# Grouping the 32-bit turns of an attention loop: one run of 16 in the second half, one run of four between the merges

### What does this kernel compute?

```python
def attention(x, ctx, Wq, Wk, Wv, Wo, bo):
    q = (x @ Wq).reshape(b, n, HEADS, D_HEAD)
    k = (ctx @ Wk).reshape(b, m, HEADS, D_HEAD)
    v = (ctx @ Wv).reshape(b, m, HEADS, D_HEAD)
    sim = jnp.einsum('bihd,bjhd->bhij', q, k) * SCALE
    attn = jax.nn.softmax(sim, axis=-1)
    out = jnp.einsum('bhij,bjhd->bihd', attn, v).reshape(b, n, HEADS * D_HEAD)
    return out @ Wo + bo
h = layernorm(x, ln1_g, ln1_b)
x = attention(h, h, a1_Wq, a1_Wk, a1_Wv, a1_Wo, a1_bo) + x
h = layernorm(x, ln2_g, ln2_b)
x = attention(h, context, a2_Wq, a2_Wk, a2_Wv, a2_Wo, a2_bo) + x
```

### What was edited?

In bodies with a projection, the turns 4 to 7 follow piece 8 in one run, and VectorE takes its drain of piece 8 ahead of their copies. The tail becomes M0, X0, X1, M1 (with C0, C1 behind it for phase 1's context), where it was X0, M0, X1, M1 (X0, M0, X1, C0, M1, C1). ScalarE does the exponentials of blocks 2 and 3 ahead of X0 and X1, and VectorE takes the reciprocals of these blocks around the first residual.

```diff
-def tail_order(nxt):
-    return ["X0", "M0", "X1", "C0", "M1", "C1"] if turned(nxt[0]) else ["X0", "M0", "X1", "M1"]
+def tail_order(nxt, proj):
+    if not proj:
+        return ["X0", "M0", "X1", "M1"]
+    return ["M0", "X0", "X1", "M1", "C0", "C1"] if turned(nxt[0]) else ["M0", "X0", "X1", "M1"]
...
                     drain_v(proj[0], 1, ub + 11)
+                    exps(*proj, 2, psS[2])
+                    exps(*proj, 3, psS[3])
...
-                    if proj and use in ("X0", "X1"):
-                        exps(*proj, 2 + int(use[1]), psS[2 + int(use[1])])
...
+                    drain_v(proj[0], 0, ub + 8)
                     drain_turned(ph, g, 4)
                     drain_turned(ph, g, 5)
-                    drain_v(proj[0], 0, ub + 8)
                     drain_turned(ph, g, 6)
                     drain_turned(ph, g, 7)
...
                     if use[0] == "M":
+                        if proj and b == 0:
+                            reciprocals(*proj, 2)
                         residual(ph, g, b)
+                        if proj and b == 0:
+                            reciprocals(*proj, 3)
...
-                    if use in ("X0", "X1") and proj:
-                        reciprocals(*proj, 2 + b)
...
-                turn_probabilities(ph, g, 4)
-                turn_probabilities(ph, g, 5)
                 piece(8)
-                turn_probabilities(ph, g, 6)
-                turn_probabilities(ph, g, 7)
+                for i in range(4, 8):
+                    turn_probabilities(ph, g, i)
                 piece(9)
```

More of the change, by code:

```diff
@@ L804, in attention @@
                     drain_v(proj[0], 1, ub + 11)
+                    exps(*proj, 2, psS[2])
+                    exps(*proj, 3, psS[3])
                 else:
                     drain_hidden(7, ub + 7)
-                order = tail_order(nxt)
+                order = tail_order(nxt, proj)
                 for use, k in zip(order, ring_places(order)):
```

### Where does the old version spend its time?

One profiled execution on the slowest core, in us unless ns is written; L12 is line 12 of the kernel. 1 busy time (PEld: TensorE's weight loads), 2 busy tenths in 40 slices (PEclk: granted clock), 3 DMA queues, 4 the chain that ended last, 5 costly groups with the idle time before them and its releaser, 6 DMA issues.

```text
span 1989.5 us, 48884 instructions
## 1 busy us (share of the span) xinstructions
PE 1953.9 (98%) x17536; PEld 1818.9 (91%) x17536; DVE 1362.3 (68%) x3708; ACT 1104.5 (56%) x4030; POOL 565.5 (28%) x552
## 2 busy tenths in 40 slices
PE   7999999999999999999999999999999999999999
PEld 6999999999989988888879999999999999999999
DVE  7776677777775743555678777776666777777665
ACT  5555576565653434545456656655556665556443
POOL 1232333222443410101012323332232332223443
PEclk9999999999999999999999999999999999999999
DMA  4200000201014020000003000011000020000000
GB/s 152 91 0 0 0 18 17 96 16 32 12 53 123 0 86 28 11 5 11 17 1 107 22 11 21 2 39 48 0 0 0 23 76 22 11 21 2 12 16 16
DMA packets 35893, 60.45 MB, mean 30 GB/s; under 512 B 6593, under 2 KB 24001, under 8 KB 34241
## 3 DMA queue, kind: packets, MB, share of 16 engines
q1 hardware_dynamic: 35344, 57.68, 9.1%
q10 hardware_dynamic: 432, 1.21, 0.2%
HBM read 52.59 MB, written 6.29 MB: 30 GB/s over the span
## 4 chain that ended last, share of the span: by engine, by line
PE 92%; DVE 4%; ACT 2%; POOL 1%; issue 1%; DMA 0%; ACTq 0%; DVEq 0%; POOLq 0%
PE psG L1503 12%; PE psG L1505 11%; PE psG L1504 11%; PE psS L1601 8%; PE psO L1638 7%; PE psS L1549 7%; PE psO L1503 5%; PE psO L1504 5%; PE psO L1505 5%; PE psS L1505 2%; PE psS L1504 2%; PE psS L1503 2%; PE psG L1515 1%; PE psO L1796 1%; PE psS L1771 1%; PE psS L1775 1%
## 5 line engine op out<-in xcount | busy, mean ns | idle before, releaser
L586 POOL TENSOR_TENSOR Pr<-Pr,rsum 128x512 f32<-128x512 f32 x352 | 372.1, 1062 | 1218.9 <-DVE rsum L1108 1216.3
L689 ACT ACTIVATE Pr<-psS,negmax 128x128 f32<-128x128 f32 x1408 | 497.7, 395 | 115.5 <-DVE negmax L1088 115.5
L1503 PE MATMUL psG<-hTh,WAh 128*128 128x256 f32 x1152 | 339.3, 295 | 6.3 <-DVE hTl L1056 4.9
L689 ACT ACTIVATION_READ_ACCUMULATOR Pr<-psS,negmax 128x1 f32 x1408 | 329.5, 234 | 0.0
L1505 PE MATMUL psG<-hTh,WAl 128*128 128x256 f32 x1152 | 326.5, 283 | 0.0
L1504 PE MATMUL psG<-hTl,WAh 128*128 128x256 f32 x1152 | 326.5, 283 | 0.0
L1088 DVE TENSOR_REDUCE negmax<-psS 128x4 f32<-128x512 f32 x352 | 222.6, 680 | 98.4 <-PE psS L1601 97.6
L1503 PE MATMUL psO<-WBh,Oh 128*128 128x256 f32 x864 | 251.8, 291 | 0.0
L1505 PE MATMUL psO<-WBh,Ol 128*128 128x256 f32 x864 | 244.4, 283 | 0.0
L1504 PE MATMUL psO<-WBl,Oh 128*128 128x256 f32 x864 | 244.2, 283 | 0.0
L1503 PEld LDWEIGHTS psG<-hTh,WAh 128*128 128x128 f32 x1152 | 221.1, 192 | 14.1 <-DVE hTl L1056 5.5
(11 more groups left out here) (182 smaller groups left out, 4326.2 us busy)
## 6 DMA issues: line engine op xcount, KB each, us to landing
cTh<-kept_hi SPq DMA_DIRECT2D x16, 256.0 KB, 2.7
cTl<-kept_lo SPq DMA_DIRECT2D x16, 256.0 KB, 2.9
cRaw<-in_ctx SPq DMA_DIRECT2D x16, 192.0 KB, 2.6
raw<-in_L_xattn_Wq SPq DMA_DIRECT2D x3, 1024.0 KB, 5.1
raw<-in_L_xattn_Wo SPq DMA_DIRECT2D x3, 1024.0 KB, 12.9
raw<-in_L_xattn_a_Wo SPq DMA_DIRECT2D x2, 1024.0 KB, 14.5
kept_hi<-cTh SPq DMA_DIRECT2D x8, 256.0 KB, 2.1
kept_lo<-cTl SPq DMA_DIRECT2D x8, 256.0 KB, 2.3
```

The source lines that it names most:

```text
L586: pool.tensor_tensor(p4, p4, rsum[:, i % 4, :].unsqueeze(2).to_broadcast([P, 4, P]), ALU.mult).then_inc(p_ready, 1)
L689: ins = act.activation(Pr[:, i % 4, h * P:(h + 1) * P], scores[:, h * P:(h + 1) * P], ACT.Exp, bias=negmax[:, i % 4, h:h + 1], accum_out=e ...
L1503: pe.matmul(ps, lh, rh, start=start, stop=False)
```

### What were the times without the change?

| what | before |
|---|---|
| time of the profiled execution, its span | 1991.67 us, 1989.5 us |
| TensorE busy | 1953.9 us, 98% |
| VectorE, ScalarE, GpSimd busy | 68%, 56%, 28% |
| share of TensorE in the chain that ended last | 92% |
| TensorE's waits for GpSimd's probabilities (L586), whole run | 2.0 us in 4 waits |
| TensorE's waits for VectorE's Z (L1027), whole run | 16.0 us in 3 waits |
| mean granted clock of TensorE | 0.997 of full speed |
| starts of the four exponentials of one block, ScalarE L689 | 410.58, 410.92, 411.26, 411.61 us |
| starts of the turns X0 and X1, with M0 between them, same body | 408.95, 412.04 us |
| starts of fp32r products one after another (L1503 to L1505) | 0.12 us apart at 256 columns, 0.23 us at 512 |

### What was predicted before the run?

TensorE, busy 98% of the span, was taken to bound the kernel. Grouping (0 to 1 us saved), GpSimd waits (about -1 us) and C1's wait (+3 us) were summed to about +2 us: 1995.5 us, range 1988 to 2002.

### Did it help?

New time over old: 1.0039, so close to no change.

The changed kernel took 2000.95 us (median of 6 runs, 1999.0 to 2003.75) against 1992.99 us for the kernel before, measured beside it (6 runs): ratio 1.0039, 95% interval 1.0028 to 1.0051. It is slower by about 8 us.

A forecast was written before the change was run, and what follows sets the result against it.

The forecast's parts named there:

- A switch between fp32r products and fp32 turns costs nothing: TensorE, all 38 bodies: removing 76 separate runs of turns saves 0 to 1 us, at 0.109 us a turn either way.
- The rival: First product behind each run: a switch costs 0.08 us, 76 save 6 us, near 1988 us; faster by over 0.2% given 0.23.
- The waits for GpSimd's probabilities, 2.0 us, may go: Turns 4 and 5 come later and block 3 is scaled earlier, so these waits may go: about -1 us.
- C1 waits 0.4 us for X1's bank in each of eight bodies, +3 us: Tail of bodies turning phase 1's context: X1's bank free near 415.8, C0 done near 415.4; 0.4 us eight times, +3 us.
- Elsewhere 16 turns between M1 and the piece that needs X1 cover the later X1: Tail of bodies without a context turn: 16 turns, 1.74 us, stand before the piece needing X1 and cover it.
- no change that matters: Whole kernel: about +2 us, 1995.5 us; 0.50 given to within 0.2%, 0.27 to slower by over 0.2%.

The follow-up runs named there:

- The run of 16 alone: Kernel before with only the second half's 16 turns in one run behind piece 8, VectorE's drain of piece 8 moved too, old tail: 1994.58 us against 1992.56, ratio 1.0008.

### Why was the prediction right on the mechanism and short on the sizes?

The names first: a body works on a group of two batch rows. At its end TensorE turns (transposes) the normalised x of two rows (X0, X1) and makes the two merges of the result (M0, M1); in eight bodies it also turns phase 1's context of two rows (C0, C1). The turns X and C, and the twelve pieces of the next group's projection, take two banks alternately, and each may start when VectorE has drained the bank's last use.

The main cause: in the eight bodies that turn the context, C1 waits for the bank of X1, because ScalarE now does two blocks of exponentials ahead of the x halves and VectorE's low half of X1, which frees that bank, comes later with them. These bodies lost 6.8 us together, 6.0 us of it at C1. With the tail of before put back in these eight bodies alone, the kernel took 1995.1 us instead of 2000.95; with C0 and C1 left in one run behind M1 but the x halves and the exponentials where they were before, so that X1's bank is free in time, 1996.6 us; in both seven of the eight bodies were as long as in the kernel before to 0.03 us. The tail alone, without the run of 16 turns, took 2001.2 us.

- *A switch between fp32r products and fp32 turns costs nothing, so grouping saves 0 to 1 us.* Right. The run of 16 alone took 1994.6 us against 1992.6, no saving; a body of a self-attention phase got 0.03 to 0.04 us shorter, one of a cross-attention phase not at all. Turns cost 0.109 us each in runs of eight and sixteen. The rival, 0.08 us a switch and 1988 us, is out: that longer record of the first product overlaps the record of the turns before it (with 16 turns in one run it begins at 196.77 us, and theirs ends at 197.01).
- *The waits for GpSimd's probabilities, 2.0 us, may go, since turns come later and a block is scaled earlier.* Wrong: 2.0 us in four waits before and after. They stand where the change does not reach: one each in the first half of the first bodies of phases 0 and 4 (36.0 and 1046.1 us in the kernel before), two in the one-layer phase 3 (770.1 and 1008.2 us).
- *C1 waits 0.4 us for X1's bank in each of eight bodies, +3 us.* The mechanism and the eight bodies are right; the size was the term that failed. The eight bodies lost 6.8 us, of which 0.8 belongs to piece 8 (below), so C1's wait cost 0.75 us each on average. In one such tail the bank came free 0.53 us after C1 could have started; C1 started 0.06 us after that, and the next run of turns 0.24 us later behind C1 than usual: 0.83 us. The forecast priced a wait as the time by which the bank is late, put that at 0.4 us, and left out the 0.3 us until TensorE is in step again. With one of the two blocks of exponentials put behind X1 in these bodies, the kernel took 1998.0 us: a tail whose bank came 0.02 us too late still lost 0.33 us, and the eight bodies lost 0.2 to 0.4 us each at C1. Why the turns behind a wait take so long to start is not shown.
- *Elsewhere 16 turns between M1 and the piece that needs X1 cover the later X1.* Right for the other 30 bodies with a projection. But the step looked at TensorE's next need only. The two attention bodies without a projection, which end in a feed-forward phase, have just 1.6 us of products between their 16 turns and the products with the values, so VectorE's copies stand on the path there, and these begin 0.9 us later behind the moved x halves. The row of this wait rose from 0.68 us,

```profile
553.85 1.09 PE L1638 MATMUL psO<-big 128*64 128x128 f32 x16 [0.68 <-DVE big L1113]
```

to 1.57 us after the change:

```profile
561.39 1.09 PE L1642 MATMUL psO<-big 128*64 128x128 f32 x16 [1.57 <-DVE big L1115]
```

  Both such bodies lost 0.89 us between the first products with the values and the scores, 1.8 us together. It is the new tail that does it: with the run of 16 alone these two waits stayed at 1.4 us together, with the tail alone they were 2.9 us.
- *Not in the forecast: piece 8 loses its cover.* Eight turns, 0.87 us, stood between pieces 7 and 8 and hid VectorE's drain of piece 6, whose bank piece 8 takes. In three last bodies of phases VectorE has a weight chunk of 1.20 to 1.26 us in front of that drain; after the change its timeline and TensorE's read, in the last body of phase 4:

```profile
1302.25 1.20 DVE L1449 TENSOR_TENSOR WAl<-raw,WAh 128x1024 fp32r<-128x1024 f32 x1
...
1304.05 0.66 DVE L1144 TENSOR_SCALAR big<-psG 128x512 f32<-128x512 f32 x1
...
1304.12 0.28 PE L1509 MATMUL psG<-hTh,WAl 128*128 128x256 f32 x1
...
1304.86 0.47 PE L1507 MATMUL psG<-WAh,hTh 128*128 128x512 f32 x1 [0.46 <-DVE big L1144]
```

  That is 0.74 us from the last product of piece 7 to piece 8 where 0.12 us is the rule, and 0.6 to 0.8 us in each of the three bodies, 2.1 us. With the run of 16 alone the three waits are there, with the tail alone they are not.

The sum in the two profiles: 6.0 (C1) + 1.8 (bodies without a projection) + 2.1 (piece 8) - 0.5 (grouping) = 9.4 us of a difference of 9.7 us in span; the medians differ by 8.0 us. TensorE's granted clock fell at different places in the two executions, and that nearly cancels: 1.5 us more behind an idle time ahead of phase 4, 0.6 and 0.8 us less in the two feed-forward phases. The same parts, added up for what each of the other five kernels kept of the change, fall inside the interval of every one.

The forecast's own terms (+3, -1, and 0 to -1 us) make +1 to +2 us. Its 1995.5 us held the right main term at half its size, counted 1 us that never came back and missed two smaller losses of 3.9 us together. The range to 2002 held the time by 1 us, owing to its width, and "no change that matters" did not come true.

On how long a wait looks: the Trainium skill, "Perfetto Trace Analysis", section "Tensor Engine Instruction (MATMUL, LD_WEIGHTS)", says that a TensorE record begins with the data prefetch, behind the semaphore wait and the queue, and that its end is estimated. The trace agrees as to the ends: C0's record lasts 0.38 us where the next turn can start 0.22 us after it began. The idle time printed at C1, 0.42 us, counts from the end of C0's record and leaves out about 0.17 us of the delay before C1 as well as the 0.24 us behind it; the distances of starts show 0.83 us lost.

### What carries over to other kernels?

Before runs of one kind are grouped to save switches, fit start distances over runs of two lengths: if they are proportional to the length, as here at 0.109 us a turn, there is little to save: 0.5 us here. Work that stands between two uses of a bank covers the drain of that bank, so for every piece moved ask which drain it hid and what else the draining engine's queue holds in the odd bodies, the first and last of a phase. And price an exposed wait with its restart: a wait on a bank 0.02 us late cost some 0.3 us here, and one 0.5 us late 0.8 us.

### What did the runs show of the hardware?

- TensorE ran near half clock for 3.5 to 6.8 us at a time. In the profiled run of the changed kernel, the scores that follow an idle time of 2.8 us and ten products ran slowly; the view by stretches has them in its second row:

```profile
1036.00:1043.00 7.00, 4.19 (x36) 4.02 (x35) 6.15 (x19) 2.53 (x3) 0.00 (x0) 1.00 0.00 0
1043.80:1047.30 3.50, 3.50 (x34) 3.28 (x33) 3.22 (x10) 0.00 (x0) 0.00 (x0) 0.54 0.02 5
```

  A granted clock of 0.54 is near the lower level of 1.2 GHz. The same 32 scores in the kernel before took 2.0 us at 1.00, behind the same idle time:

```profile
1036.80:1038.80 2.00, 2.00 (x33) 1.86 (x32) 1.83 (x8) 0.00 (x0) 0.00 (x0) 1.00 0.04 8
```

  This came to 1.5 us here. At the openings of the two feed-forward phases the kernel before stood near half clock for 6.8 us each (granted 0.56), the changed one for 3.5 us (0.55). Whether the drop behind the 2.8 us is commoner with the new tail is open: it shows in four of the five profiled executions with that tail, and in neither of the two without it. A drop in phase 0's first body (0.66 from 37 to 42 us) shows in two of the seven.
- A record of a turn is 273 ns long (median), but turns start 0.109 us apart. The Trainium skill, "TensorE: Matmul & The Clock Gate", "Part 4: PE-mode transpose", gives about 275 ns for a 128 x 128 bf16 transpose in one kernel; the record's length is within 2 ns of that here for fp32, while 2.5 turns start in that time.
